# Token mixing with its output squares on ScalarE, its row sums from the residual's accumulator, and every second z copy on VectorE

## The chip, the cores and the metric

The kernel runs on one core of a Trainium2 chip. The metric is the device time of one launch in microseconds: the median of three runs before the change was 2986.4 us (2985.9 to 2986.43).

## The reference

One layer: a token mixing (WKV) with a residual, then a mixture of experts with a residual. The change touches the first only.

```python
x = x + wkv(time_decay, time_first, layernorm(x), ctx)     # x, ctx: (8, 512, 1024)
x = x + experts(layernorm(x), Wg, bg, W1, W2)

def wkv(time_decay, time_first, k, v):                     # a scan over the 512 tokens, per channel
    w, u = -exp(time_decay), time_first
    y_t = (e1 * aa + e2 * v_t) / (e1 * bb + e2)            # e1, e2: exponents made safe by a running maximum
    aa, bb = e1b * aa + e2b * v_t, e1b * bb + e2b
def layernorm(x): return (x - mean(x)) / sqrt(var(x) + 1e-5)
```

The second `layernorm` gives z, the rows that the experts read; `z @ Wg + bg` gives the routing logits. Its mean and variance are the output statistics spoken of here.

## The kernel before

`token_mixing` runs first and `feed_forward` after it, with a barrier between them; the experts need all logits. Every engine has its own program; semaphores tie them together, and each engine runs its instructions strictly in the order written.

The work is staged by batch (`b` = 0 to 7, 512 tokens, which are four tiles `t` of 128 rows) and, inside one, by chunk (`c` = 0 to 7, 128 channels). A chunk passes through the engines like this:

- TensorE (`transpose_chunk`, L627) turns exp(k) and exp(k)v into channel-major form in PSUM, one chunk ahead of the rest.
- ScalarE (`scaled_now`, L346 and L347) copies the first token and scales the rest.
- VectorE (`scan`, L457, and `combine`, L467) runs the two recurrences and gives numerator and denominator, `dn`.
- ScalarE (`reciprocal`, L321 and L323) takes 1/denominator as exp of minus a logarithm.
- GpSimd (`quotient`, L239, called q(c) below) multiplies `dn` by it.
- ScalarE (`factor`, L329) makes a correction 2 - d of the quotient's denominator, and GpSimd (`correct`, L247) multiplies it in, which gives y.
- TensorE (`transpose_y`, L638) turns y back, and VectorE (`residual`, L481) adds x: that is x1.

In ScalarE's loop for chunk c the order is: reciprocal of chunk c-1, scaled_now of chunk c+1, other work, factor of chunk c-1, a copy of z. In GpSimd's loop it is: quotient c, other work, correct c. The other work is, per batch b:

- GpSimd: four products exp(k)v for batch b+1 (`weigh_values`, L233) at c = 0, 2, 3 and 5; the Newton step of the output statistics of batch b-1 (`refined(OUT)`, L261 to L270) at c = 4; that of the input statistics of batch b+2 at c = 6.
- ScalarE: four exponentials for batch b+1 (`exp_k`, L313) at c = 0 to 3; the seeds of the output statistics (`seed`, L301 and L304) at c = 5; four normalisations of x1 to z (`normalise`, L360) at c = 6 and 7; eight copies of transposed z from PSUM (`copy_z_t`, L337), one per chunk, for batch b-2.
- VectorE: eight residuals, eight output statistics (`output_stats`, L436, with `aggregate`, L448) after chunks 1 and 4, eight input statistics after chunks 5 and 6.
- TensorE: transposes of z (`transpose_z`, L600) into one PSUM bank, `ps_z`, and the routing products (`route`, L610). A transpose into `ps_z` waits for the copy of the one before.

The last batch has no exponentials and no `weigh_values`; its own z goes through a separate tail. The first batch has no output work of a batch before it, and z copies begin with b = 2 (one at the end of b = 1).

Of the kernel before, what the change touches and what calls it, by code (L numbers as in the profile page):

```python
# [41 lines left out]
def token_mixing(nc, x, v, time_decay, time_first, w_gate, b_gate, out, z_dram, z_out, logits, ident):  # L42
# [14 lines left out]
    with ExitStack() as ctx:  # L57
# [33 lines left out]
        lg_sb = sb("lg_sb", [P, E])  # L91

# [43 lines left out]
        gate_in = sem("gate_in")  # L136
        gate_done = sem("gate_done")
# [28 lines left out]

        def wait_late(engine, b, i):
            if on_dve(b, i):
                engine.wait_ge(zt_copied_dve, late_at[b, i])
            else:  # L170
                engine.wait_ge(zt_copied, CC * (B - 2) + late_at[b, i])
# [51 lines left out]
        def _(pool):  # L223
# [28 lines left out]
            def refined(side, b, part=0, tiles=slice(0, TT)):  # L252

                def step(instruction):
                    made[0] += 1
                    instruction.then_inc(refine, 1)
                    pool.wait_ge(refine, made[0])

                seed, var_e, neg_mean, square, fix, half = (ln_tmp[:, side, k, tiles] for k in range(1, 7))
                pool.wait_ge(mv_ready[side], b + 1 + part)  # L260
                nc.gpsimd.tensor_scalar(var_e, mv[:, side, tiles, 1], LN_EPS, None, ALU.add)  # L261
                step(nc.gpsimd.tensor_scalar(neg_mean, mv[:, side, tiles, 0], -1.0, None, ALU.mult))
# [28 lines left out]
        def _(act):  # L291
# [6 lines left out]
            def seed(side, b, part=0, tiles=slice(0, TT)):  # L298

                act.wait_ge(mv_ready[side], b + 1 + part)  # L300
                nc.scalar.activation(ln_tmp[:, side, 0, tiles], mv[:, side, tiles, 1], ACT.Ln,  # L301
                                     bias=eps[:, 0:1]).then_inc(log_done[side], 1)
# [4 lines left out]
            def exp_k(b, t):  # L307

                if t == 0:
# [4 lines left out]
                                     scale=rstd[:, IN, t:t + 1]).then_inc(ek_ready, 1)  # L314

# [47 lines left out]
            def batch(b):  # L363
                for c in range(CC):
# [4 lines left out]
                    if c == 5 and b:  # L369
                        seed(OUT, b - 1)  # L370
# [61 lines left out]
        def _(dve):  # L432
# [5 lines left out]
            def input_stats(b, h):  # L438
                for t in range(TT):
# [4 lines left out]
            def aggregate(side, b, tiles=range(TT)):  # L444

                dve.wait_ge(bn_done[side], 2 * TT * b + TT + tiles[-1] + 1)
# [24 lines left out]
            def residual(b, h, t):  # L471
# [9 lines left out]
                nc.vector.tensor_tensor(x1_sb[:, t, cols], x_sb[:, b % XB, t, cols], ps_y[:, i % 2],  # L481
                                        ALU.add).then_inc(x1_ready, 1)
# [5 lines left out]

            def chunk(b, c):
                scan(b, c)  # L490
                combine(b, c)

            def batch(b):
# [7 lines left out]
                if b:  # L501
                    output_stats(b - 1, 0)
                else:
                    input_stats(1, 1)
                    aggregate(IN, 1)
                chunk(b, 2)
                if b:
                    residual(b - 1, 1, 0)
                    residual(b - 1, 1, 1)
                chunk(b, 3)  # L510
                if b:
                    residual(b - 1, 1, 2)
                    residual(b - 1, 1, 3)
                chunk(b, 4)
                if b:
                    output_stats(b - 1, 1)
                    aggregate(OUT, b - 1)
                chunk(b, 5)
                if b + 2 < B:
                    input_stats(b + 2, 0)  # L520
                chunk(b, 6)
                if b + 2 < B:
                    input_stats(b + 2, 1)
# [66 lines left out]
        def _(pe):  # L590
# [3 lines left out]
            def transpose_z(b, i):  # L594
# [3 lines left out]
                at_least(pe, zt_copied, CC * b + i)  # L598
# [5 lines left out]
            def route(b, t):  # L604

                col = E * (TT * b + t)
                for h in range(2):
                    pe.wait_ge(zt_copied, CC * b + 2 * t + h + 1)
# [1433 lines left out]
```

## Time and profile before

| | |
|---|---|
| median of three runs | 2986.4 us |
| the profiled execution | 2985.0 us |
| its span | 2983.3 us |
| token mixing | until about 417 us of the span |
| mean granted TensorE clock | 0.949 |

The profile shows one execution. A timeline row gives the start and the length of one instruction, and in brackets the idle time of its engine ahead of it with what ended that. Neighbours on one engine overlap by some 0.1 us, so that the distance between two starts, not the length, is what an instruction costs. The token mixing is short beside the experts, but the experts start when it has ended.

### The profile page before, as it was taken

To read this page: it belongs to the slowest core of one execution; us is meant where nothing else is said; L and a number is where in the kernel's file an instruction comes from. 1 tells how busy PE (TensorE), PEld (TensorE's weight loads), DVE (VectorE), ACT (ScalarE), POOL (GpSimd) and SP (SyncE) were. 2 spreads that over 40 slices of the span, in tenths; PEclk is the share of its full clock that TensorE was granted. 3 is DMA by queue.
4 is the path that set the end of the run, shared out by engine and by line. 5 is a ranking of instruction groups with operands and counts; after the bars stand their busy time and mean duration, and the time that the engine had idled before them with its cause. 6 is when DMAs were issued, how large, how long until landed. Compare 5 with 4: busy or idle time off the path is not lost.

```text
span 2983.3 us, 35190 instructions
## 1 busy us (share of the span) xinstructions
PE 2757.3 (92%) x12708; PEld 2310.0 (77%) x12708; DVE 2266.1 (76%) x2446; ACT 1384.2 (46%) x2009; POOL 1432.9 (48%) x961
## 2 busy tenths in 40 slices
PE   3577755999999999999999999999999999999997
PEld 2567744788888888888888888888888888888886
DVE  7999877876588877666778776666887766667774
ACT  5788733344454434444544344445443444444332
POOL 5989733335473343344633443446533433346333
PEclk9666767999999999999999999999999999999999
DMA  4444432456665456465754474566554744454435
GB/s 169 169 177 162 170 120 71 155 170 218 220 216 199 154 161 176 155 197 198 259 193 161 129 222 148 195 220 234 178 183 141 201 155 151 148 206 170 154 136 113
DMA packets 274649, 518.73 MB, mean 174 GB/s; under 512 B 15536, under 2 KB 124080, under 8 KB 271664
## 3 DMA queue, kind: packets, MB, share of 16 engines
q1 hardware_dynamic: 260512, 482.41, 46.8%
q0 software_dynamic: 13968, 34.08, 5.2%
q8 instruction: 103, 1.69, 0.2%
q14 instruction: 66, 0.54, 0.1%
HBM read 326.66 MB, written 189.79 MB: 173 GB/s over the span
## 4 chain that ended last, share of the span: by engine, by line
PE 80%; DVE 4%; issue 1%; POOL 0%; ACT 0%; DMA 0%; DVEq 0%; ACTq 0%; POOLq 0%
PE bank L1921 26%; PE bank L1923 26%; PE bank L1922 26%; DVE w_lo L1530 1%; DVE w_sum L1530 1%; PE bank L1914 1%; PE bank L1902 0%; DVE later_payload L1530 0%; DVE over L1530 0%; DVE counts L1573 0%; DVE hp L1530 0%; DVE later_hot L1530 0%; DVE x_lo L1530 0%; DMA raw<-z_rows,index 0%; POOL out_dram L1286 0%
## 5 line engine op out<-in xcount | busy, mean ns | idle before, releaser
L1921 PE MATMUL bank<-x_hi,w_hi 128*128 128x512 f32 x1792 | 701.2, 391 | 4.7 <-DVE hp L1530 3.4
L1923 PE MATMUL bank<-x_hi,w_lo 128*128 128x512 f32 x1792 | 697.7, 389 | 0.0
L1922 PE MATMUL bank<-x_lo,w_hi 128*128 128x512 f32 x1792 | 697.2, 389 | 0.0
L1921 PE MATMUL bank<-v_hi,h_hi 128*128 128x512 f32 x1792 | 697.1, 389 | 0.0
L1922 PE MATMUL bank<-v_lo,h_hi 128*128 128x512 f32 x1792 | 697.1, 389 | 0.0
L1923 PE MATMUL bank<-v_hi,h_lo 128*128 128x512 f32 x1792 | 697.1, 389 | 0.0
L1530 DVE TENSOR_TENSOR h_lo<-h_lo,h_hi 128x1024 fp32r<-128x1024 f32 x224 | 343.2, 1532 | 200.5 <-ACT h_hi L1354 200.1
L1354 ACT CAST h_hi<-h_lo 128x1024 fp32r<-128x1024 f32 x224 | 235.6, 1052 | 537.8 <-DMA h_lo<-h_rows 530.5
L1921 PEld LDWEIGHTS bank<-x_hi,w_hi 128*128 128x128 f32 x1792 | 336.4, 188 | 77.2 <-ACT w_hi L1330 4.4
L1923 PEld LDWEIGHTS bank<-x_hi,w_lo 128*128 128x128 f32 x1792 | 336.4, 188 | 70.5
L1922 PEld LDWEIGHTS bank<-v_lo,h_hi 128*128 128x128 f32 x1792 | 336.4, 188 | 70.1
L1923 PEld LDWEIGHTS bank<-v_hi,h_lo 128*128 128x128 f32 x1792 | 336.4, 188 | 69.6
L1921 PEld LDWEIGHTS bank<-v_hi,h_hi 128*128 128x128 f32 x1792 | 336.4, 188 | 69.6
L1922 PEld LDWEIGHTS bank<-x_lo,w_hi 128*128 128x128 f32 x1792 | 336.6, 188 | 68.2
L1251 POOL TENSOR_TENSOR hs<-hp 128x512 f32<-128x512 f32 x64 | 87.3, 1364 | 617.9 <-ACT hp L1375 617.9
L1530 DVE TENSOR_TENSOR w_lo<-w_sum,w_hi 128x512 fp32r<-128x512 f32 x256 | 222.0, 883 | 123.3 <-ACT w_hi L1330 123.3
L1820 DVE SCALAR_TENSOR_TENSOR c<-bank,weight,c 128x512 f32<-128x512 f32 x384 | 270.1, 742 | 51.1 <-PE bank L1923 50.8
L1277 POOL TENSOR_TENSOR ta<-b 128x512 f32<-128x512 f32 x48 | 75.1, 1597 | 439.7 <-DVE v_lo L1530 439.7
L1372 ACT ACTIVATE hp<-hp 128x512 f32<-128x512 f32 x192 | 121.1, 633 | 338.8 <-DVE hp L1530 338.8
L1366 ACT COPY kept<-bank 128x512 f32<-128x512 f32 x192 | 112.7, 587 | 298.2 <-PE bank L1923 298.2
L1530 DVE TENSOR_TENSOR w_lo<-raw,w_hi 128x512 fp32r<-128x512 f32 x192 | 143.1, 745 | 135.2 <-ACT w_hi L1330 135.2
L1530 DVE TENSOR_TENSOR w_sum<-raw 128x512 f32<-128x512 f32 x128 | 187.1, 1500 | 20.3 <-issue 7.7
(207 smaller groups left out, 4124.6 us busy)
## 6 DMA issues: line engine op xcount, KB each, us to landing
h_lo<-h_rows SPq DMA_DIRECT2D x224, 512.0 KB, 4.1
raw<-in_L_ffn_W_dram SPq DMA_DIRECT2D x64, 1024.0 KB, 5.4
h_rows<-hs SPq DMA_DIRECT2D x64, 1024.0 KB, 4.4
b<-in_L_ffn_W_dram SPq DMA_DIRECT2D x120, 512.0 KB, 6.1
h_rows<-hp SPq DMA_DIRECT2D x64, 768.0 KB, 3.4
x_lo<-x_cols SPq DMA_DIRECT2D x21, 1024.0 KB, 8.2
x_sb<-in_x_dram SPq DMA_DIRECT2D x32, 512.0 KB, 4.7
v_sb<-in_ctx_dram SPq DMA_DIRECT2D x32, 512.0 KB, 9.4
```

The source lines that it names most:

```text
L1251: nc.gpsimd.tensor_tensor(hs[:, 0], h21, h22, ALU.add).then_inc(h_sum_done, 1)
L1277: nc.gpsimd.tensor_tensor(out[:, r], left[:, r], right[:, r], ALU.subtract).then_inc(t_done, 1)
L1354: nc.scalar.copy(h_slot[ml % 4][0][:], h_slot[ml % 4][1][:].bitcast(F32)).then_inc(h_hi_done, 1)
L1366: nc.scalar.copy(kept[:, j], bank[4 * (n % 2) + (0, 1, 0)[j]][:]).then_inc(kept_done, 1)
L1372: nc.scalar.activation(hp[:, j], hp[:, j], ACT.Gelu).then_inc(gelu_done, 1)
L1530: return nc.vector.tensor_tensor(o, a, b, op)
L1820: nc.vector.scalar_tensor_tensor(target, y_bank(g, i, t)[:], weight[:, e, s:s + 1], target, ALU.mult, ALU.add).then_inc(y_dve, 1)
L1914: last = nc.tensor.transpose(quad_bank(j)[:, c * P:(c + 1) * P], rows0[:, j // 2, k * P:(k + 1) * P], ident[:])
L1921: nc.tensor.matmul(out, lh, rh, start=first, stop=False, skip_group_check=True)
L1922: nc.tensor.matmul(out, lh, rl, start=False, stop=False, skip_group_check=True)
L1923: return nc.tensor.matmul(out, ll, rh, start=False, stop=stop, skip_group_check=True)
```

## The change

It moves the output statistics of batches 0 to 6 off VectorE's statistics instructions. The residual becomes a `scalar_tensor_tensor` whose accumulator sums its row of 512; a new `mean` on VectorE adds the two half sums and divides by -1024; a new `square` on ScalarE squares x1 minus the mean over 1024 columns and sums them into the variance. The seed and the Newton step read these sums. The Newton step moves from chunk 4 to chunk 5 and loses one of its seven instructions. The third residual of the second half comes one chunk earlier, ahead of chunk 3; the input statistics are spread over chunks 4 to 6. On VectorE, z copies 1, 3, 5 and 7 stand between scans and product (`combine`) of the same chunk, and ScalarE keeps copies 0, 2, 4 and 6. The last batch keeps its statistics.

```diff
@@ GpSimd, refined @@
+                if side == OUT and b != B - 1:
+                    neg_mean = mean_of[:, b % 2, 1, tiles]
+                    pool.wait_ge(squared, TT * (b + 1))
+                    pool.wait_ge(mean_ready, b + 1)
+                    step(nc.gpsimd.tensor_scalar(var_e, square_sum[:, b % 2, tiles], 1.0 / C, LN_EPS, ALU.mult, ALU.add))
...
-                    if b and c == 4:
+                    if b and c == 5:
                         refined(OUT, b - 1)
@@ ScalarE @@
+            def square(b, t):
+
+                act.wait_ge(mean_ready, b + 1)
+                at_least(act, squared, TT * b + t - 1)
+                at_least(act, ln_ready[OUT], b - 1)
+                nc.scalar.activation(squares[:, t % 2], x1_sb[:, t], ACT.Square, bias=mean_of[:, b % 2, 1, t:t + 1],
+                                     accum_out=square_sum[:, b % 2, t:t + 1]).then_inc(squared, 1)
...
-                    if c == 5 and b:
-                        seed(OUT, b - 1)
...
-                    if c in (6, 7) and b:
-                        normalise(b - 1, 2 * (c - 6))
+                    if c == 7 and b:
+                        normalise(b - 1, 2)
                     if before[0] >= 0:
                         factor(*before)
+                    if c in (4, 5) and b:
+                        square(b - 1, 2 * (c - 4))
+                        square(b - 1, 2 * (c - 4) + 1)
+                    if c == 5 and b:
+                        seed(OUT, b - 1)
+                    if c == 6 and b:
+                        normalise(b - 1, 0)
                     if c in (6, 7) and b:
                         normalise(b - 1, 2 * (c - 6) + 1)
...
-                    if c <= 6 and b >= 2:
+                    if c in (1, 3, 5) and b >= 2:
                         copy_z_t(b - 2, c + 1)
@@ VectorE @@
+                nc.vector.scalar_tensor_tensor(x1_sb[:, t, cols], x_sb[:, b % XB, t, cols], 1.0, ps_y[:, i % 2],
+                                               ALU.mult, ALU.add,
+                                               accum_out=row_sum[:, b % 2, h, t:t + 1]).then_inc(x1_ready, 1)
+
+            def mean(b):
...
+                nc.vector.tensor_tensor(mean_of[:, b % 2, 0], row_sum[:, b % 2, 0], row_sum[:, b % 2, 1],
+                                        ALU.add).then_inc(half_mean, 1)
+                dve.wait_ge(half_mean, b + 1)
+                nc.vector.tensor_scalar(mean_of[:, b % 2, 1], mean_of[:, b % 2, 0], -1.0 / C, None,
+                                        ALU.mult).then_inc(mean_ready, 1)
...
             def chunk(b, c):
                 scan(b, c)
+                if b >= 2 and c in (1, 3, 5, 7):
+                    copy_z_t(b - 2, c)
                 combine(b, c)
...
                 chunk(b, 1)
-                if b:
-                    output_stats(b - 1, 0)
...
                     residual(b - 1, 1, 0)
                     residual(b - 1, 1, 1)
+                    residual(b - 1, 1, 2)
                 chunk(b, 3)
                 if b:
-                    residual(b - 1, 1, 2)
                     residual(b - 1, 1, 3)
+                    mean(b - 1)
                 chunk(b, 4)
-                if b:
-                    output_stats(b - 1, 1)
-                    aggregate(OUT, b - 1)
+                if b + 2 < B:
+                    input_stats(b + 2, 0, range(0, 2))
...
@@ TensorE @@
-                at_least(pe, zt_copied, CC * b + i)
+                if i:
+                    wait_copied(pe, b, i - 1)
...
```

Three places in the order of the instructions, all in a middle batch. On ScalarE, from the factor of chunk 3 to the reciprocal that follows the next factor (`dn<-dn,two` is the factor, `recip<-dn` the first half of a reciprocal, `ln_tmp` the seed). Before:

```order
L329 ACTIVATE dn<-dn,two 128x512
L337 COPY z_t<-ps_z 128x512
L321 ACTIVATE recip<-dn 128x512
L323 ACTIVATE recip<-recip 128x512
L301 ACTIVATE ln_tmp<-mv,eps 128x4
L304 ACTIVATE ln_tmp<-ln_tmp 128x4
L346 COPY dn<-ps_dn 128x2
L347 ACTIVATE now<-ps_dn,scale_b 128x1024
L329 ACTIVATE dn<-dn,two 128x512
L337 COPY z_t<-ps_z 128x512
L321 ACTIVATE recip<-dn 128x512
```

Now, the same stretch:

```order
L362 ACTIVATE dn<-dn,two 128x512
L346 ACTIVATE squares,square_sum<-x1_sb,mean_of 128x1024 x2
L354 ACTIVATE recip<-dn 128x512
L356 ACTIVATE recip<-recip 128x512
L379 COPY dn<-ps_dn 128x2
L380 ACTIVATE now<-ps_dn,scale_b 128x1024
L362 ACTIVATE dn<-dn,two 128x512
L346 ACTIVATE squares,square_sum<-x1_sb,mean_of 128x1024 x2
L322 ACTIVATE ln_tmp<-square_sum,eps 128x4
L329 ACTIVATE ln_tmp<-ln_tmp 128x4
L370 COPY z_t<-ps_z 128x512
L354 ACTIVATE recip<-dn 128x512
```

After each of two factors there now stand two squares in front of the next reciprocal, and the seed has moved from ahead of `now` to behind the second pair.

On GpSimd, from the quotient of chunk 4 (`dn<-dn,recip`) to the correction of chunk 5 (`y_sb<-dn`). Before:

```order
L239 TENSOR_TENSOR dn<-dn,recip 128x1024
L261 TENSOR_SCALAR ln_tmp<-mv 128x4
L262 TENSOR_SCALAR ln_tmp<-mv 128x4
L264 TENSOR_TENSOR ln_tmp<-ln_tmp 128x4
L265 TENSOR_TENSOR ln_tmp<-ln_tmp 128x4
L266 TENSOR_SCALAR ln_tmp<-ln_tmp 128x4
L269 TENSOR_TENSOR rstd<-ln_tmp 128x4
L270 TENSOR_TENSOR shift<-ln_tmp,rstd 128x4
L247 TENSOR_TENSOR y_sb<-dn 128x512
L239 TENSOR_TENSOR dn<-dn,recip 128x1024
L233 TENSOR_TENSOR v_sb<-ek,v_sb 128x1024
L247 TENSOR_TENSOR y_sb<-dn 128x512
```

Now:

```order
L253 TENSOR_TENSOR dn<-dn,recip 128x1024
L261 TENSOR_TENSOR y_sb<-dn 128x512
L253 TENSOR_TENSOR dn<-dn,recip 128x1024
L278 TENSOR_SCALAR ln_tmp<-square_sum 128x4
L284 TENSOR_TENSOR ln_tmp<-ln_tmp 128x4
L285 TENSOR_TENSOR ln_tmp<-ln_tmp 128x4
L286 TENSOR_SCALAR ln_tmp<-ln_tmp 128x4
L289 TENSOR_TENSOR rstd<-ln_tmp 128x4
L290 TENSOR_TENSOR shift<-mean_of,rstd 128x4
L247 TENSOR_TENSOR v_sb<-ek,v_sb 128x1024
L261 TENSOR_TENSOR y_sb<-dn 128x512
```

The Newton step has left the place between quotient and correction of chunk 4, where now nothing stands, and sits in chunk 5 beside the product `v_sb<-ek,v_sb`.

On VectorE, chunks 1 to 3 (`ps_dn<-decay,ps_dn` are the scans, `dn<-...` the product, `x1_sb<-x_sb,ps_y` a residual). Before:

```order
L457 SCALAR_TENSOR_TENSOR ps_dn<-decay,ps_dn 128x512 x2
L467 SCALAR_TENSOR_TENSOR dn<-ps_dn,scale_a,now 128x2x511
L436 BN_STATS bn<-x1_sb 128x6 x4
L457 SCALAR_TENSOR_TENSOR ps_dn<-decay,ps_dn 128x512 x2
L467 SCALAR_TENSOR_TENSOR dn<-ps_dn,scale_a,now 128x2x511
L481 TENSOR_TENSOR x1_sb<-x_sb,ps_y 128x512 x2
L457 SCALAR_TENSOR_TENSOR ps_dn<-decay,ps_dn 128x512 x2
L467 SCALAR_TENSOR_TENSOR dn<-ps_dn,scale_a,now 128x2x511
L481 TENSOR_TENSOR x1_sb<-x_sb,ps_y 128x512 x2
```

Now:

```order
L495 SCALAR_TENSOR_TENSOR ps_dn<-decay,ps_dn 128x512 x2
L548 COPY z_t<-ps_z 128x512
L505 SCALAR_TENSOR_TENSOR dn<-ps_dn,scale_a,now 128x2x511
L495 SCALAR_TENSOR_TENSOR ps_dn<-decay,ps_dn 128x512 x2
L505 SCALAR_TENSOR_TENSOR dn<-ps_dn,scale_a,now 128x2x511
L524 SCALAR_TENSOR_TENSOR x1_sb,row_sum<-x_sb,ps_y 128x512 x3
L495 SCALAR_TENSOR_TENSOR ps_dn<-decay,ps_dn 128x512 x2
L548 COPY z_t<-ps_z 128x512
L505 SCALAR_TENSOR_TENSOR dn<-ps_dn,scale_a,now 128x2x511
L524 SCALAR_TENSOR_TENSOR x1_sb,row_sum<-x_sb,ps_y 128x512
```

The four statistics after chunk 1 are gone, a copy stands between scans and product of chunks 1 and 3, and three residuals instead of two come ahead of chunk 3.

## Rows read from the trace of the kernel before

**Rows 1.** Engine busy time in one middle batch (window view, columns in its first line):

```profile
core 0: us, PE busy (x) PEld busy (x) DVE busy (x) ACT busy (x) POOL busy (x), PEclk, DMA share, GB/s
...
225.80:271.94 46.14, 35.73 (x205) 34.17 (x205) 42.86 (x55) 37.34 (x61) 40.85 (x35) 0.70 0.50 183
```

**Rows 2.** Waits in the token mixing (total us, times, longest us):

```profile
ACT dn L329 <- POOL dn L239: 66.5, 52, 2.9
...
POOL dn L239 <- ACT recip L323: 33.3, 25, 18.4
...
ACT dn L346 <- PE ps_dn L627: 15.7, 10, 5.4
...
ACT recip L321 <- DVE dn L467: 3.6, 2, 2.1
```

**Rows 3.** Timeline of GpSimd, one middle batch (start, length, engine, line, operation, idle before):

```profile
231.68 2.35 POOL L239 TENSOR_TENSOR dn<-dn,recip 128x1024 f32<-128x1024 f32 x1
...
233.99 2.35 POOL L233 TENSOR_TENSOR v_sb<-ek,v_sb 128x1024 f32<-128x1024 f32 x1
...
236.30 1.29 POOL L247 TENSOR_TENSOR y_sb<-dn 128x512 f32<-128x512 f32 x1
...
237.54 2.35 POOL L239 TENSOR_TENSOR dn<-dn,recip 128x1024 f32<-128x1024 f32 x1
...
239.97 0.23 POOL L261 TENSOR_SCALAR ln_tmp<-mv 128x4 f32<-128x4 f32 x1
...
241.70 0.20 POOL L270 TENSOR_TENSOR shift<-ln_tmp,rstd 128x4 f32<-128x4 f32 x1
...
243.09 2.35 POOL L239 TENSOR_TENSOR dn<-dn,recip 128x1024 f32<-128x1024 f32 x1
...
249.07 2.37 POOL L239 TENSOR_TENSOR dn<-dn,recip 128x1024 f32<-128x1024 f32 x1
...
261.18 2.37 POOL L239 TENSOR_TENSOR dn<-dn,recip 128x1024 f32<-128x1024 f32 x1 [0.33 <-ACT recip L323]
...
267.06 2.38 POOL L239 TENSOR_TENSOR dn<-dn,recip 128x1024 f32<-128x1024 f32 x1
...
271.94 2.37 POOL L239 TENSOR_TENSOR dn<-dn,recip 128x1024 f32<-128x1024 f32 x1 [0.32 <-ACT recip L323]
```

**Rows 4.** Timeline of ScalarE in the same batch:

```profile
236.36 0.28 ACT L301 ACTIVATE ln_tmp<-mv,eps 128x4 f32<-128x4 f32 x1
...
236.79 0.14 ACT L346 COPY dn<-ps_dn 128x2 f32<-128x2 f32 x1
...
269.47 0.72 ACT L329 ACTIVATE dn<-dn,two 128x512 f32<-128x512 f32 x1 [1.09 <-POOL dn L239]
...
270.10 0.57 ACT L337 COPY z_t<-ps_z 128x512 f32<-128x512 f32 x1
...
270.56 0.63 ACT L321 ACTIVATE recip<-dn 128x512 f32<-128x512 f32 x1
```

**Rows 5.** ScalarE instructions by form in the token mixing (busy us, mean ns, idle before):

```profile
L347 ACT ACTIVATE now<-ps_dn,scale_b 128x1024 f32<-128x1024 f32 x64 | 71.7, 1120 | 0.0
...
L360 ACT ACTIVATE z_sb<-x_sb,shift,rstd 128x1024 f32<-128x1024 f32 x28 | 34.5, 1232 | 0.0
...
L346 ACT COPY dn<-ps_dn 128x2 f32<-128x2 f32 x64 | 9.5, 149 | 15.9 <-PE ps_dn L627 15.7
```

**Rows 6.** VectorE instructions by form in the token mixing, same columns:

```profile
L436 DVE BATCH_NORM_STATS2 bn<-x_sb 128x6 f32<-128x512 f32 x128 | 79.0, 679 | 4.4 <-DMA x_sb<-in_x_dram 4.4
...
L481 DVE TENSOR_TENSOR x_sb<-x_sb,ps_y 128x512 f32<-128x512 f32 x64 | 41.2, 679 | 5.6 <-PE ps_y L638 5.2 <-ACT z_sb L360 0.2
...
L563 DVE SCALAR_TENSOR_TENSOR v_sb<-ek,v_sb 128x1024 f32<-128x1024 f32 x4 | 7.9, 2056 | 3.9 <-ACT ek L360 3.9
...
L448 DVE BATCH_NORM_AGGREGATE mv<-bn 128x2 f32<-128x12 f32 x64 | 6.9, 169 | 0.6
...
L548 DVE COPY z_t<-ps_dn 128x512 f32<-128x512 f32 x4 | 2.6, 683 | 0.9 <-PE ps_dn L679 0.9
```

**Rows 7.** Timeline of GpSimd in the last batch:

```profile
370.23 2.36 POOL L239 TENSOR_TENSOR dn<-dn,recip 128x1024 f32<-128x1024 f32 x1 [2.83 <-ACT recip L323]
```

More of the change, by code:

```diff
@@ L91, in token_mixing @@
         lg_sb = sb("lg_sb", [P, E])
+        row_sum = sb("row_sum", [P, 2, 2, TT])
+        mean_of = sb("mean_of", [P, 2, 2, TT])
+        square_sum = sb("square_sum", [P, 2, TT])
+        squares = sb("squares", [P, 2, C], BF16)
         ps_dn = ps("ps_dn", [P, 2, 2, T])
@@ L136, in token_mixing @@
         gate_in = sem("gate_in")
+        half_mean = sem("half_mean")
+        mean_ready = sem("mean_ready")
+        squared = sem("squared")
         gate_done = sem("gate_done")
@@ L165, in late_tile, with wait_copied @@
             return PE_TILES[j] if b == B - 1 else j
+        def wait_copied(engine, b, i):
+            if i % 2:
+                engine.wait_ge(zt_copied_dve, CC // 2 * b + i // 2 + 1)
+            else:
+                engine.wait_ge(zt_copied, CC // 2 * b + i // 2 + 1)
         def wait_late(engine, b, i):
             if on_dve(b, i):
-                engine.wait_ge(zt_copied_dve, late_at[b, i])
+                engine.wait_ge(zt_copied_dve, CC // 2 * (B - 2) + late_at[b, i])
             else:
-                engine.wait_ge(zt_copied, CC * (B - 2) + late_at[b, i])
+                engine.wait_ge(zt_copied, CC // 2 * (B - 2) + late_at[b, i])
         block = ctx.enter_context(nc.Block())
@@ L259, in refined @@
                 seed, var_e, neg_mean, square, fix, half = (ln_tmp[:, side, k, tiles] for k in range(1, 7))
-                pool.wait_ge(mv_ready[side], b + 1 + part)
-                nc.gpsimd.tensor_scalar(var_e, mv[:, side, tiles, 1], LN_EPS, None, ALU.add)
-                step(nc.gpsimd.tensor_scalar(neg_mean, mv[:, side, tiles, 0], -1.0, None, ALU.mult))
+                if side == OUT and b != B - 1:
[3 more added lines that the diff above has]
+                    step(nc.gpsimd.tensor_scalar(var_e, square_sum[:, b % 2, tiles], 1.0 / C, LN_EPS, ALU.mult, ALU.add))
+                else:
+                    pool.wait_ge(mv_ready[side], (1 if side == OUT else b + 1) + part)
+                    nc.gpsimd.tensor_scalar(var_e, mv[:, side, tiles, 1], LN_EPS, None, ALU.add)
+                    step(nc.gpsimd.tensor_scalar(neg_mean, mv[:, side, tiles, 0], -1.0, None, ALU.mult))
                 pool.wait_ge(seed_ready[side], b + 1 + part)
@@ L298, in seed @@
             def seed(side, b, part=0, tiles=slice(0, TT)):
-                act.wait_ge(mv_ready[side], b + 1 + part)
-                nc.scalar.activation(ln_tmp[:, side, 0, tiles], mv[:, side, tiles, 1], ACT.Ln,
-                                     bias=eps[:, 0:1]).then_inc(log_done[side], 1)
+                if side == OUT and b != B - 1:
+                    act.wait_ge(squared, TT * (b + 1))
+                    nc.scalar.activation(ln_tmp[:, side, 0, tiles], square_sum[:, b % 2, tiles], ACT.Ln,
+                                         bias=eps[:, 0:1], scale=1.0 / C).then_inc(log_done[side], 1)
+                else:
+                    act.wait_ge(mv_ready[side], (1 if side == OUT else b + 1) + part)
+                    nc.scalar.activation(ln_tmp[:, side, 0, tiles], mv[:, side, tiles, 1], ACT.Ln,
+                                         bias=eps[:, 0:1]).then_inc(log_done[side], 1)
                 act.wait_ge(log_done[side], b + 1 + part)
@@ L436, in stats_of, with input_stats @@
                 nc.vector.bn_stats(bn[:, side, t, h], src[:, t, h * HALF:(h + 1) * HALF]).then_inc(bn_done[side], 1)
-            def input_stats(b, h):
-                for t in range(TT):
+            def input_stats(b, h, tiles=range(TT)):
+                for t in tiles:
                     if h == 0:
@@ L444, in aggregate @@
             def aggregate(side, b, tiles=range(TT)):
-                dve.wait_ge(bn_done[side], 2 * TT * b + TT + tiles[-1] + 1)
+                dve.wait_ge(bn_done[side], 2 * TT * (0 if side == OUT else b) + TT + tiles[-1] + 1)
                 for t in tiles:
@@ L487, in output_stats, with copy_z_t @@
                     stats_of(OUT, x1_sb, t, h)
+            def copy_z_t(b, i):
+                t, h = i // 2, i % 2
+                dve.wait_ge(zt_ready, CC * b + i + 1)
+                at_least(dve, lg_done, TT * b + t - 1)
+                nc.vector.tensor_copy(z_t[:, t % 2, 4 * h:4 * h + 4].rearrange("p c n -> p (c n)"),
+                                      ps_z[:]).then_inc(zt_copied_dve, 1)
             def chunk(b, c):
                 scan(b, c)
+                if b >= 2 and c in (1, 3, 5, 7):
+                    copy_z_t(b - 2, c)
                 combine(b, c)
@@ L500, in batch @@
                 chunk(b, 1)
-                if b:
-                    output_stats(b - 1, 0)
-                else:
+                if b == 0:
                     input_stats(1, 1)
@@ L596, in transpose_z @@
                 pe.wait_ge(z_ready, TT * b + t + 1)
-                at_least(pe, zt_copied, CC * b + i)
+                if i:
+                    wait_copied(pe, b, i - 1)
+                elif b:
+                    wait_copied(pe, b - 1, CC - 1)
                 for c in range(4):
@@ L607, in route @@
                 for h in range(2):
[L608 removed]
+                    wait_copied(pe, b, 2 * t + h)
                     for c in range(4 * h, 4 * h + 4):
```

16 lines of the change are left out of this document (12 added, 4 removed).

## The prediction

> **What bounds the kernel now.** I read the window view first. One middle batch takes 46.14 us, and in it VectorE is busy 42.86, GpSimd 40.85, ScalarE 37.34 and TensorE 35.73 us [rows 1]. VectorE is the fullest, but four engines lie within 10 us of one another, so occupancy alone doesn't say which of them a batch waits for. That is asked of the list of waits. There the reader is to look at who ends whose wait around the reciprocal and the quotient. ScalarE's factor waited 66.5 us in total for GpSimd's quotient, and GpSimd's quotient 33.3 us for ScalarE's reciprocal (18.4 of it once, at the start), but ScalarE's reciprocal waited for VectorE's product 3.6 us in all, twice [rows 2]. So VectorE's results lie ready when ScalarE comes to them, and ScalarE and GpSimd wait for each other.
>
> The timeline of GpSimd shows that loop. From quotient 3 to quotient 4 it is 5.86 us: quotient 2.31, product exp(k)v 2.31, correction 1.24, one behind the other, no gap. From 4 to 5 it is 5.55 us with the Newton step between, and from 5 to 6 it is 5.98 [rows 3]. Where nothing stands between quotient and correction (1 to 2) it is 4.88 us, and there the round goes over ScalarE: quotient at 267.06, factor at 269.47 (2.41 later), z copy, reciprocal, next quotient at 271.94 (2.47 later) [rows 3, 4]. The copy takes 0.46 us of that from start to start [rows 4]. Without it ScalarE's round would be 4.42. So a chunk takes the longer of two things: GpSimd's own work, or 4.42 us plus all that ScalarE has between a factor and the next reciprocal. A batch that becomes longer moves the end one for one, since the experts start when token mixing has ended.
>
> **The change part by part.**
>
> *The squares.* Two follow the factor at c = 4 and two at c = 5, so they stand in the ScalarE round, before the reciprocal that GpSimd waits for next. No row has this operation with its sum. A normalisation, 1024 columns as well, takes 1.232 us [rows 5]; ScalarE starts the next instruction about 0.1 us before the end of one (factor at 269.47, 0.72 long, copy at 270.10 [rows 4]), which makes 1.13 each. One end: a square costs what the scaled copy of 1024 columns costs, 1.12 less 0.1, and its sum nothing, 2.04 for two. The other: the sum is read out by an instruction of its own as long as the smallest here, 0.149 us [rows 5], 2.56 for two. I take 2.26, since the normalisation is the nearest row.
>
> Quotient 3 to 4: 4.42 + 2.26 = 6.68 us on ScalarE's side, against 5.86 of GpSimd work: **+0.82**.
>
> Quotient 4 to 5: the seed also stands behind the squares now. It took 0.43 us (236.36 to 236.79 [rows 4]), and I allow 0.10 for its wait for the last sum. The z copy of c = 5 stays, 0.46. So 4.42 + 2.26 + 0.53 + 0.46 = 7.67, against 5.55: **+2.12**. GpSimd's only work beside it is the correction: the Newton step that filled this place has gone to c = 5.
>
> Quotient 5 to 6: normalisations 0 and 1 stand before the next reciprocal and wait for the Newton step, which only now begins behind quotient 5. At c = 4 it ended 4.36 us after its quotient's start (237.54 to 241.70, and 0.20 [rows 3]); with one instruction fewer, of some 0.29 (seven in 1.73 plus 0.20 us), that is 4.07. Two normalisations add 2.26, reciprocal to quotient 1.38 (270.56 to 271.94 [rows 3, 4]): 7.71 us. GpSimd's own work there, 4.07 + 2.31 + 1.24 = 7.62, hides under it. Against 5.98: **+1.73**.
>
> *The z copies.* ScalarE's rounds at c = 0 and c = 2 lose one. GpSimd's idle time before the quotients there, 0.33 and 0.32 us [rows 3], can go, no more, because its own work then ends last: **-0.65**. At c = 4 and c = 6 the loss of the copy is already in the sums above.
>
> *VectorE.* A batch drops eight statistics of 0.679 and four aggregations of 0.169 us, and gains four copies of 0.683 and two small instructions like an aggregation: -5.43 - 0.68 + 2.73 + 0.34 = -3.0 us. The residual with an accumulator has no row; between the plain one, 0.679, and half of the 1024 columns that a summing product takes in 2.056 us, 1.03 [rows 6], it adds 0 to 2.8 us. VectorE's balance is therefore -3.0 to -0.2 us, and I count it as nothing, because its results lie ready (3.6 us in two waits [rows 2]). What covers its new waits is the same lead. The copy ahead of the product holds the product up by 0.68, the residual ahead of chunk 3 holds scan 3 up until TensorE has turned its tile, and both are followed by a reciprocal that comes later in any case.
>
> This is where the Trainium skill speaks against my view. Its page "Perfetto Trace Analysis", section "Identifying the Most-Contended Engine", calls the engine with the highest occupancy the most contended and says to optimise it first. By that rule the sum would be a gain, since VectorE has the highest occupancy and is relieved. The trace doesn't bear it out: the waits name two emptier engines.
>
> *The sum.* A middle batch (b = 2 to 6) gains 0.82 + 2.12 + 1.73 - 0.65 = 4.02 us, five of them 20.1. Batch 1 has no z copies at these places: 4.67 - 0.46 = 4.2. In batch 7 no product covers chunk 3, so its first step is 6.68 - 4.88 = 1.80, which makes 5.65 - 0.65. But there quotient 3 waited 2.83 us [rows 7], 2.5 more than usual, on a row of TensorE work that follows VectorE's residuals. These come earlier by four statistics less a copy, 4 x 0.6 - 0.6 = 1.8 us: 3.2 is left. Together 20.1 + 4.2 + 3.2 = 27.5 us. On the profiled 2985.0 us that is 3012.5. This execution stands 1.4 under the median of 2986.4, which I add: **3014 us**, 0.9% slower. Bounds of a square alone (14 pairs, -0.22 to +0.30) give -3 to +4.
>
> **The rivals.**
>
> *Faster: VectorE sets the batch.* The place is the product that the reciprocal reads. If the reciprocal follows VectorE's lead and not the quotient, each of seven batches shortens by the middle of VectorE's balance, 1.6 us: -11, so 2975. It decides where ScalarE idles in front of a reciprocal for lack of a product. For it speaks the occupancy, 42.86 of 46.14 [rows 1], against it 3.6 us of such waiting [rows 2]. Chance 0.07.
>
> *No change: the squares are covered.* They are 14 pairs, 32 us, and ScalarE has 66.5 us of waiting for quotients [rows 2] to put them in. It would need squares that start before the factor or a GpSimd that is late anyway; only the 0.65 of copies would then show, six times, -4, which gives 2982 to 2987. Against it: covering at c = 4 allows a pair 5.86 - 4.42 = 1.44 us, less than any row allows. Chance 0.07.
>
> *Given back at the batch's head.* ScalarE's first copy of a chunk waits for TensorE, 15.7 us in ten waits, 5.4 of it once [rows 2]; the rest is some 10 us. If copies on two engines free TensorE earlier there, most of it goes, -9 on the forecast: 3005. Against it: the transposes at the head come behind GpSimd's fourth product, which moves along with the delay. Chance 0.10.
>
> *More loss: one z bank, two copiers.* Each z transpose and routing product now waits in turn for VectorE and ScalarE, and TensorE runs everything else in order behind it. If this makes every batch with z copies lose what the last one lost at quotient 3, 2.5 us [rows 7], six of them add 15: 3029. For it: VectorE comes to copy 1 only after scan 1, where ScalarE had copied a little sooner. Chance 0.12.
>
> **How the numbers follow.** The forecast, 3007 to 3022, has 0.64. The range 3000 to 3035 takes in the two rivals that end slower, with the bounds of a square on either side; outside lie the first two rivals and a tail, under 0.2 together. A measurement of this kernel can tell about 0.2%, 6 us, from no change. Faster than that: 0.07; within it: 0.07; slower: 0.64 + 0.10 + 0.12 = 0.86.
>
> **What would show it.** In the profile after, a middle batch of about 50 us; GpSimd's distances 3 to 4, 4 to 5 and 5 to 6 near 6.7, 7.7 and 7.7 us; GpSimd idle some 0.8 us before quotient 4 and 3 before quotient 5, released by ScalarE's reciprocal. I am wrong if those distances are unchanged, if reciprocals wait for VectorE's product, or if a middle batch is under 46 us.

## The result and the profile after

The changed kernel took 3012.57 us (median; 3009.92 to 3021.26), the kernel before 2986.41 us in the runs beside it: a ratio of 1.0092, 95% interval 1.0070 to 1.0114. The forecast was 3014. The profiled execution took 3014.63 us with a span of 3012.9; that of before 2985.0 and 2983.3.

First the window view of the kernel after: two middle batches, and the tail from the last quotient to the start of the experts.

```profile
core 0: us, PE busy (x) PEld busy (x) DVE busy (x) ACT busy (x) POOL busy (x), PEclk, DMA share, GB/s
224.13:273.51 49.38, 34.19 (x193) 32.70 (x193) 43.26 (x59) 39.99 (x65) 40.63 (x35) 0.69 0.45 167
273.51:323.52 50.01, 33.67 (x193) 31.90 (x193) 44.48 (x59) 39.87 (x65) 40.65 (x34) 0.69 0.48 173
...
414.48:449.27 34.79, 33.19 (x172) 32.54 (x172) 17.48 (x30) 11.59 (x19) 6.47 (x16) 0.56 0.44 177
```

A middle batch now takes 49 to 50 us instead of 46.14 [rows 1], and ScalarE is busy 40.0 instead of 37.3. VectorE is not relieved: 43.3 and 44.5, where the kernel before has 42.86 in [rows 1] and 43.2 to 43.6 in the batches 2 to 5, cut like these from quotient 0 to quotient 0. The tail took 34.79 us at a mean granted clock of 0.56 (TensorE's clock as a share of its full 2.4 GHz). The same stretch of the kernel before, in the same view and with the same 172 groups on TensorE:

```profile
392.12:417.90 25.78, 23.65 (x172) 22.99 (x172) 17.60 (x31) 11.41 (x19) 6.52 (x17) 0.79 0.60 239
```

Here it took 25.78 us, at 0.79. I take the time apart by these marks, the starts of GpSimd's quotients. Quotient 0 of batch 1, before and after:

```profile
78.37 2.38 POOL L239 TENSOR_TENSOR dn<-dn,recip 128x1024 f32<-128x1024 f32 x1
...
75.90 2.36 POOL L253 TENSOR_TENSOR dn<-dn,recip 128x1024 f32<-128x1024 f32 x1
```

Up to batch 1 the kernel after is 2.5 us ahead. Over the batches 1 to 7 (from quotient 0 of batch 1 to quotient 7 of batch 7) it takes 338.6 us against 313.8: **+24.8**. The tail adds 9.0, and the experts take 1.8 less. Together +29.6, which is the difference of the two spans.

Second, who waits for whom (token mixing; total us, times, longest us):

```profile
ACT dn L362 <- POOL dn L253: 64.4, 51, 2.9
...
POOL dn L253 <- ACT recip L356: 54.0, 26, 16.5
...
ACT dn L379 <- PE ps_dn L695: 16.0, 11, 5.1
...
ACT recip L354 <- DVE dn L505: 3.6, 2, 2.1
...
ACT z_t L370 <- PE ps_z L668: 0.2, 1, 0.2
```

ScalarE's factor still waits for GpSimd's quotient as it did [rows 2], the reciprocal still waits for VectorE's product 3.6 us in two waits, and GpSimd's quotient now waits 54.0 us for ScalarE's reciprocal instead of 33.3. Most of the loss shows there, on the loop of those two engines.

Third, GpSimd's timeline in a middle batch, quotients 3 to 6 (start, length, engine, line, operation, idle before); it answers to [rows 3]:

```profile
240.61 2.33 POOL L253 TENSOR_TENSOR dn<-dn,recip 128x1024 f32<-128x1024 f32 x1
...
247.23 2.36 POOL L253 TENSOR_TENSOR dn<-dn,recip 128x1024 f32<-128x1024 f32 x1 [0.73 <-ACT recip L356]
...
254.91 2.36 POOL L253 TENSOR_TENSOR dn<-dn,recip 128x1024 f32<-128x1024 f32 x1 [3.17 <-ACT recip L356]
...
262.62 2.35 POOL L253 TENSOR_TENSOR dn<-dn,recip 128x1024 f32<-128x1024 f32 x1
```

From 3 to 4 it is 6.62 us, from 4 to 5 7.68, from 5 to 6 7.71. GpSimd idles 0.73 us before quotient 4 and 3.17 before quotient 5, both times until ScalarE's reciprocal comes.

What ScalarE does meanwhile, in its timeline from the factor of c = 5 on (against [rows 4]):

```profile
249.62 0.72 ACT L362 ACTIVATE dn<-dn,two 128x512 f32<-128x512 f32 x1 [1.40 <-POOL dn L253]
250.24 1.13 ACT L346 ACTIVATE squares<-x_sb,mean_of 128x1024 bf16<-128x1024 f32 x1
...
251.38 1.13 ACT L346 ACTIVATE squares<-x_sb,mean_of 128x1024 bf16<-128x1024 f32 x1
...
252.63 0.30 ACT L322 ACTIVATE ln_tmp<-square_sum,eps 128x4 f32<-128x4 f32 x1
...
253.08 0.57 ACT L370 COPY z_t<-ps_z 128x512 f32<-128x512 f32 x1
253.54 0.63 ACT L354 ACTIVATE recip<-dn 128x512 f32<-128x512 f32 x1
```

Between factor and reciprocal stand two squares, the seed and the z copy. From the start of the one to the start of the other it is 3.92 us (249.62 to 253.54); in [rows 4], with a copy alone between them, it was 1.09 (269.47 to 270.56).

### The profile page after: what moved, and what is told of

The parts are those of the page before. It is cut to its first block, busy times and chain, and to the rows that moved or that the text cites. A ratio compares the mean times of both kernels' runs of the same rounds, so it can differ in the third digit from the quotient of the medians.

```text
span 3012.9 us, 35288 instructions
## 1 busy us (share of the span) xinstructions
PE 2766.8 (92%) x12708; PEld 2318.0 (77%) x12708; DVE 2262.0 (75%) x2456; ACT 1405.8 (47%) x2041; POOL 1428.6 (47%) x954
## 4 chain that ended last, share of the span: by engine, by line
PE 78%; DVE 4%; issue 1%; POOL 1%; DMA 0%; ACT 0%; DVEq 0%; ACTq 0%; POOLq 0%
PE bank L1989 25%; PE bank L1991 25%; PE bank L1990 25%; DVE w_sum L1598 1%; DVE w_lo L1598 1%; PE bank L1982 1%; POOL out_dram L1354 1%; PE bank L1970 0%; DVE later_payload L1598 0%; DVE over L1598 0%; DVE counts L1641 0%; DVE hp L1598 0%; DVE later_hot L1598 0%; DMA h_lo<-h_rows 0%; DVE x_lo L1598 0%
```

## The experiments

The change has three parts: the squares, the moved Newton step, the copies on VectorE. The step (e9) and the copies (e2) were tried alone; the squares never without the moved step, but with it and without the copies (e5), shortened (e3) and in another place (e4). Two runs test the rival that VectorE sets the batch and the mis-sized last batch, and two follow surprises. Distances are from quotient to quotient in a middle batch unless another is named. The kernel before had medians of 2985.8, 2988.0 and 2988.3 us beside e1 to e4, e5 to e8, and e9; each ratio is to the runs beside it, and not quite the quotient of the two medians.

**e1: VectorE relieved, nothing else.** Of the kernel before, the statistics of the residual read 32 columns of each half instead of 512, except in the last batch.

```diff
-                    stats_of(OUT, x1_sb, t, h)
+                    if b == B - 1:
+                        stats_of(OUT, x1_sb, t, h)
+                    else:
+                        nc.vector.bn_stats(bn[:, OUT, t, h],
+                                           x1_sb[:, t, h * HALF:h * HALF + 32]).then_inc(bn_done[OUT], 1)
```

> The kernel before, with the output statistics of batches 0 to 6 taken over 32 columns of each half instead of 512 (this leaves out most of that sum, nothing else is touched). VectorE is relieved by 8 x 0.5 = 4 us a batch, more than the change relieved it by, and no other engine gets anything. Theory (ScalarE and GpSimd set the batch): the distances from quotient to quotient stay as they were, 46 us a middle batch; only the last batch may gain up to 3 us, where TensorE waited for the residuals: 2983 to 2987. Rival (VectorE sets the batch): 4 us in each of seven batches, 2958; half of that, 2972, if VectorE binds in half the chunks.

Measured: 2982.79 us, ratio 0.9992 (0.9982 to 1.0001). A middle batch in the window view (columns as above):

```profile
223.28:269.54 46.26, 34.49 (x193) 32.57 (x192) 40.05 (x56) 37.19 (x62) 40.89 (x35) 0.70 0.51 182
```

and two of its waits:

```profile
DVE ps_dn L457 <- ACT now L347: 45.1, 42, 2.6
...
ACT recip L321 <- DVE dn L467: 3.6, 2, 2.1
```

The first of them in the kernel before:

```profile
DVE ps_dn L457 <- ACT now L347: 23.8, 18, 2.5
```

VectorE is busy 2.8 us less than in [rows 1] (3.5 less in the mean of the batches 2 to 5, from quotient 0 to quotient 0) and the batch is as long as before. What VectorE got it spends waiting for ScalarE (45.1 us in 42 waits instead of 23.8 in 18), and the reciprocal's wait for its product is what it was. So VectorE does not set the middle batches. Only in the last batch, from quotient 2 to quotient 3, did the relief bring something: 4.86 us instead of 8.01. By the Trainium skill, "Perfetto Trace Analysis", section "Identifying the Most-Contended Engine", the engine with the highest occupancy was the one to relieve first; this measurement speaks against that rule in this loop.

**e9: the moved Newton step alone.** Of the kernel before, the step goes from c = 4 to c = 5, and normalisation 0 behind the factor of c = 6. No squares, no other copies.

```diff
-                    if b and c == 4:
+                    if b and c == 5:
                         refined(OUT, b - 1)
...
-                    if c in (6, 7) and b:
-                        normalise(b - 1, 2 * (c - 6))
+                    if c == 7 and b:
+                        normalise(b - 1, 2)
                     if before[0] >= 0:
                         factor(*before)
+                    if c == 6 and b:
+                        normalise(b - 1, 0)
```

> The kernel before with only the Newton step of the output statistics moved from chunk 4 to chunk 5 and normalisation 0 behind the factor, as the change has them; statistics on VectorE, no squares, all copies on ScalarE. Theory: quotient 4 to 5 falls from 5.55 to 4.9, with nothing left between quotient and correction, and 5 to 6 rises from 5.98 to 4.36 + 2.26 + 0.46 + 1.38 = 8.5, because two normalisations and a copy now stand between the end of the step and the next reciprocal: +1.8 a batch, 12 in seven, 2998. Rival (the step costs the same wherever it stands, GpSimd has its work to do either way): distances 4 to 6 in sum as before, 11.5, and 2986.

Measured: 3000.48 us, ratio 1.0038 (1.0025 to 1.0051). Quotients 4, 5 and 6 on GpSimd:

```profile
240.66 2.37 POOL L239 TENSOR_TENSOR dn<-dn,recip 128x1024 f32<-128x1024 f32 x1
...
245.53 2.37 POOL L239 TENSOR_TENSOR dn<-dn,recip 128x1024 f32<-128x1024 f32 x1 [0.32 <-ACT recip L323]
...
254.06 2.35 POOL L239 TENSOR_TENSOR dn<-dn,recip 128x1024 f32<-128x1024 f32 x1 [0.60 <-ACT recip L323]
```

4 to 5 is 4.87 us, the bare ScalarE round; 5 to 6 is 8.53. Together 13.4 against the 11.53 of before. The step filled a gap at c = 4 that stays empty without it, and at c = 5 it is in the way. It costs 1.9 us over these two distances in a middle batch, with not one square in the kernel. In all it is 12 us by the medians, and 7.8 in the trace over the batches 1 to 7 (321.6 us against 313.8); by how much single executions differ in that sum is told in the next section.

**e3: squares over 128 of the 1024 columns**, all else as in the changed kernel.

```diff
-                nc.scalar.activation(squares[:, t % 2], x1_sb[:, t], ACT.Square, bias=mean_of[:, b % 2, 1, t:t + 1],
+                nc.scalar.activation(squares[:, t % 2, 0:P], x1_sb[:, t, 0:P], ACT.Square, bias=mean_of[:, b % 2, 1, t:t + 1],
```

> The changed kernel with the squares over 128 of 1024 columns (leaves out most of the variance's sum). A square falls from 1.13 to 0.38 us. Theory: the time of the squares lies in the round that GpSimd waits for, so quotient 3 to 4 falls from 6.62 to GpSimd's own 5.86, 4 to 5 from 7.69 to about 6.2, 5 to 6 stays at 7.7, and a middle batch is 2.2 us shorter; six batches and 3 in the last: -16 us against the changed kernel's 3012.6, 2996. Rival (the loss comes from the waits of VectorE and TensorE, the squares lie in idle time): 3012, distances as in the changed kernel.

Measured: 2995.35 us, ratio 1.0032 (1.0019 to 1.0045). Quotients 3 to 6 on GpSimd:

```profile
236.72 2.36 POOL L253 TENSOR_TENSOR dn<-dn,recip 128x1024 f32<-128x1024 f32 x1
...
242.57 2.37 POOL L253 TENSOR_TENSOR dn<-dn,recip 128x1024 f32<-128x1024 f32 x1
...
248.78 2.37 POOL L253 TENSOR_TENSOR dn<-dn,recip 128x1024 f32<-128x1024 f32 x1 [1.67 <-ACT recip L356]
...
256.50 2.36 POOL L253 TENSOR_TENSOR dn<-dn,recip 128x1024 f32<-128x1024 f32 x1
```

With short squares 3 to 4 falls back to 5.85 and 4 to 5 to 6.21; 5 to 6 stays at 7.72, because that distance belongs to the Newton step and the normalisations.

**e4: the squares ahead of the factor**, of the changed kernel.

```diff
-                    if before[0] >= 0:
-                        factor(*before)
                     if c in (4, 5) and b:
                         square(b - 1, 2 * (c - 4))
                         square(b - 1, 2 * (c - 4) + 1)
+                    if before[0] >= 0:
+                        factor(*before)
```

> The changed kernel with the two squares of c = 4 and of c = 5 ahead of the factor instead of behind it, where ScalarE waits 1.4 us (2.0 to 2.2 before the change) for the quotient. Same work on every engine. Theory: the squares fall into that wait, quotient 3 to 4 goes to 5.86 and 4 to 5 to 5.4 to 5.7, 5 to 6 stays at 7.7 because of the Newton step and the two normalisations behind it: a middle batch 2.8 us shorter, 2 to 3 us in the last, -19 us, 2994. Rival (ScalarE has no room, its total work is what costs): within 5 us of the changed kernel's 3012.6.

Measured: 2992.09 us, ratio 1.0021 (1.0010 to 1.0032). Quotients 3 to 6 on GpSimd:

```profile
231.33 2.36 POOL L253 TENSOR_TENSOR dn<-dn,recip 128x1024 f32<-128x1024 f32 x1
...
237.20 2.37 POOL L253 TENSOR_TENSOR dn<-dn,recip 128x1024 f32<-128x1024 f32 x1
...
242.52 2.37 POOL L253 TENSOR_TENSOR dn<-dn,recip 128x1024 f32<-128x1024 f32 x1 [0.77 <-ACT recip L356]
...
250.25 2.37 POOL L253 TENSOR_TENSOR dn<-dn,recip 128x1024 f32<-128x1024 f32 x1
```

and the factor of c = 5 on ScalarE:

```profile
239.60 0.72 ACT L362 ACTIVATE dn<-dn,two 128x512 f32<-128x512 f32 x1 [0.38 <-POOL dn L253]
```

The same 28 squares now cost nothing at 3 to 4 (5.87) and 2.4 us less at 4 to 5 (5.32 against 7.68; one middle batch has 6.56): they run while ScalarE would have waited for the quotient, and of that wait 0.38 us is left instead of 1.40. This takes 20 us off the changed kernel. So the rival "the squares are covered" was wrong only through the place where they stand.

**e5: squares and Newton step, the z copies all back on ScalarE.**

```diff
-                    if c in (1, 3, 5) and b >= 2:
+                    if c <= 6 and b >= 2:
                         copy_z_t(b - 2, c + 1)
...
                 scan(b, c)
-                if b >= 2 and c in (1, 3, 5, 7):
-                    copy_z_t(b - 2, c)
                 combine(b, c)
```

> The changed kernel with all eight z copies back on ScalarE, one a chunk; squares, sums and Newton step as in the change. Theory: copies again stand in ScalarE's rounds of chunks 4 and 6, 0.46 us each, and the 0.65 of a batch's gain is gone: quotient 3 to 4 at 7.1, 4 to 5 at 7.7, 5 to 6 at 8.2, 1 to 2 at 4.9; a middle batch 1.6 us longer than the changed kernel's, together +9, 3022. Rival (interleaved copies cost TensorE waits that the change pays): shorter than the changed kernel, under 3010.

Measured: 3024.01 us, ratio 1.0116 (1.0092 to 1.0141). Quotients 3 to 6 on GpSimd:

```profile
243.43 2.35 POOL L250 TENSOR_TENSOR dn<-dn,recip 128x1024 f32<-128x1024 f32 x1
...
250.54 2.36 POOL L250 TENSOR_TENSOR dn<-dn,recip 128x1024 f32<-128x1024 f32 x1 [1.20 <-ACT recip L353]
...
258.24 2.35 POOL L250 TENSOR_TENSOR dn<-dn,recip 128x1024 f32<-128x1024 f32 x1 [3.17 <-ACT recip L353]
...
266.42 2.36 POOL L250 TENSOR_TENSOR dn<-dn,recip 128x1024 f32<-128x1024 f32 x1 [0.61 <-ACT recip L353]
```

3 to 4 and 5 to 6 grow by 0.49 and 0.47 us over the changed kernel, 1 to 2 is back at 4.86. So inside the change a copy that leaves ScalarE is worth its 0.46 us. The batches 1 to 7 take 346.7 us together, against 338.6 in the changed kernel: the copies give back 8 us of its loss.

**e2: the copies on VectorE alone**, of the kernel before.

```diff
-                    if c <= 6 and b >= 2:
+                    if c in (1, 3, 5) and b >= 2:
                         copy_z_t(b - 2, c + 1)
...
                 scan(b, c)
+                if b >= 2 and c in (1, 3, 5, 7):
+                    copy_z_t(b - 2, c)
                 combine(b, c)
```

> The kernel before with only the move of z copies 1, 3, 5 and 7 to VectorE, between scans and product; statistics, residual and Newton step as before. VectorE gets 4 x 0.68 = 2.7 us a batch more work, ScalarE 1.9 us less. Theory: GpSimd's idle 0.33 and 0.32 us before two quotients a batch goes, and 0.1 between quotients 5 and 6, in six batches: -4 us, 2982, with quotient 1 to 2 at 4.5 instead of 4.88. Rival (VectorE sets the batch): +2.7 in six batches, 3002. Rival (one z bank, two copiers): ScalarE waits for TensorE's z transposes, up to +15, 3001, with GpSimd idle over 1 us before quotients 2 or 4.

Measured: 2986.67 us, ratio 1.0005 (0.9996 to 1.0013): a miss, the expected gain of 4 us is not in the total. In the trace 1 to 2 fell to 4.50 us as expected, and the batches 1 to 7 together to 311.2, 2.5 less than before; but 2 to 3 came to 7.03 in one batch and 6 to 7 to 6.55 in two. One of its waits tells of them:

```profile
ACT z_t L344 <- PE ps_z L620: 7.1, 8, 2.4
```

ScalarE's own z copies now wait for TensorE's transposes into the one z bank, 7.1 us in eight waits, where the kernel before has 2.8 in two and the changed kernel 0.2 in one (last row of its waits above). This is the rival of one bank and two copiers. It is real, but small, and the changed kernel escapes it. The length of its squares is not the reason, for with short squares (e3) these waits are 1.0 us in two; which part of the change spares it no run tells apart.

**e6: the last batch's order alone**, of the kernel before: four statistics go from behind chunk 1 to behind chunk 4, in the last batch only.

```diff
                 chunk(b, 1)
-                if b:
+                if b and b != B - 1:
                     output_stats(b - 1, 0)
-                else:
+                elif b == 0:
...
                 chunk(b, 4)
+                if b == B - 1:
+                    output_stats(b - 1, 0)
```

> The kernel before with one reorder: in the last batch alone VectorE takes the output statistics of the first halves after chunk 4, together with those of the second halves, instead of after chunk 1. No work added or removed. Theory, after the run with thin statistics, where the last batch lost 3.1 us and no other batch anything: the residuals that TensorE waits for come 2.4 us earlier, quotient 2 to 3 falls from 8.0 to about 5, -3 us, 2983. Rival (the gain there came from less VectorE work, not from its place): 2986.

Measured: 2986.22 us, ratio 0.9988 (0.9973 to 1.0002). GpSimd's quotients 2 and 3 of the last batch:

```profile
364.70 2.35 POOL L239 TENSOR_TENSOR dn<-dn,recip 128x1024 f32<-128x1024 f32 x1 [0.32 <-ACT recip L323]
...
369.55 2.34 POOL L239 TENSOR_TENSOR dn<-dn,recip 128x1024 f32<-128x1024 f32 x1 [0.33 <-ACT recip L323]
```

In the kernel before, quotient 2 of that batch and, in [rows 7], quotient 3:

```profile
362.22 2.35 POOL L239 TENSOR_TENSOR dn<-dn,recip 128x1024 f32<-128x1024 f32 x1 [0.32 <-ACT recip L323]
```

2 to 3 is 4.85 us instead of 8.01, and the wait of 2.83 [rows 7] is down to the usual 0.33, with not a statistic fewer. So the stall goes when the four statistics leave the place ahead of the residuals; e1, where they stay there and are thin, has 4.86. The change has no statistics in that place either, and its 2 to 3 of the last batch is 4.85: it gives back the same 3.2 us there. In the total, 3 us can't be told from no change.

**e8: e2 and e6 together.** Its diff is those two.

> The kernel before with z copies 1, 3, 5 and 7 on VectorE, whose quotients gave back 2.5 us in the trace, and the last batch's statistics after chunk 4. Theory: the two add up, -2.5 and -3: 2981, a fifth of a per cent under the kernel before, about as much as can be told. Rival (copies of the last batch bring back TensorE's wait): 2984 to 2986.

Measured: 2988.17 us, ratio 0.9999 (0.9986 to 1.0012): a miss. In the last batch 2 to 3 is 4.86 us, but 4 to 5 is 9.19. GpSimd there:

```profile
367.83 2.35 POOL L246 TENSOR_TENSOR dn<-dn,recip 128x1024 f32<-128x1024 f32 x1
...
377.02 2.36 POOL L246 TENSOR_TENSOR dn<-dn,recip 128x1024 f32<-128x1024 f32 x1 [3.63 <-ACT recip L330]
```

The wait of 3.63 leads to ScalarE's z copy, which waits for TensorE's transpose:

```profile
375.17 0.59 ACT L344 COPY z_t<-ps_z 128x512 f32<-128x512 f32 x1 [3.18 <-PE ps_z L622]
```

and on TensorE that transpose stands behind a routing product that waits for VectorE's z copy:

```profile
372.31 1.87 PE L632 MATMUL ps_lg<-wg_sb,z_t 128*128 128x4 f32 x8 [5.29 <-DVE z_t L501]
374.04 1.09 PE L622 MATMUL ps_z<-ident,z_sb 128*128 128x128 f32 x4
```

VectorE reached that copy only behind statistics, an aggregation and two scans. It is the mechanism of e2 again, at a worse place (3.18 us in one wait, 2.4 at most in e2), and it ate what the order had gained.

**e7: the mean in 3 + 1 columns**, of the changed kernel. It asks whether the 1983 ns of a 128x4 instruction (last section) hang on its number of columns.

```diff
-                nc.vector.tensor_scalar(mean_of[:, b % 2, 1], mean_of[:, b % 2, 0], -1.0 / C, None,
-                                        ALU.mult).then_inc(mean_ready, 1)
+                for cut in (slice(0, 3), slice(3, 4)):
+                    last = nc.vector.tensor_scalar(mean_of[:, b % 2, 1, cut], mean_of[:, b % 2, 0, cut], -1.0 / C, None,
+                                                   ALU.mult)
+                last.then_inc(mean_ready, 1)
```

> The changed kernel with the second of the mean's two instructions (128 x 4, 0.17 us long in the last batch and 2.29 in others) cut into one of three columns and one of one. [...]

Measured: 3013.03 us, ratio 1.0078 (1.0048 to 1.0108), the time of the changed kernel. The first of the two pieces (form view, as in [rows 6]):

```profile
L536 DVE TENSOR_SCALAR mean_of<-mean_of 128x3 f32<-128x3 f32 x7 | 13.9, 1982 | 0.2
```

It was expected at 0.17 us and takes 1.98: a miss. Three columns wait as long as four.

## Why the prediction was right, and where its terms were off

**Which loop sets the time: right.** The step "occupancy alone doesn't say" rested on two waits of 3.6 us. e1 is its proof: VectorE relieved by 2.8 us a batch, no gain. e2 is the other half of it: four copies more on VectorE, no loss. The faster rival falls with them.

**The square, 2.26 us a pair: right as a sum.** The forms of the kernel after:

```profile
L346 ACT ACTIVATE squares<-x_sb,mean_of 128x1024 bf16<-128x1024 f32 x28 | 31.7, 1133 | 0.0
...
L346 ACT ACTIVATION_READ_ACCUMULATOR squares<-x_sb,mean_of 128x1 f32 x28 | 5.2, 187 | 0.0
```

In the timeline a square starts 1.14 us after the one before it (250.24, 251.38). I took 1.13, from a normalisation. The square itself is shorter than that (1133 ns against 1232), and the read-out of its sum takes the difference. The low bound left the sum free and the high one charged it in full; neither holds.

**The three distances: right.** 6.68, 7.67 and 7.71 were forecast, 6.62, 7.68 and 7.71 measured. e3 and e9 show the causes apart: 3 to 4 and 4 to 5 are the squares' and move with them, 5 to 6 is the Newton step's and doesn't.

**The copies, -0.65: right in kind.** 1 to 2 fell by 0.38. The other place, at the batch's head, varies: 7 to 0 and 0 to 1 together took 11.9 to 12.2 us between middle batches before and 10.8 to 11.8 after, about 0.7 less in the mean, where I had counted 0.33. That is inside what executions differ by: in e6, whose middle batches are those of the kernel before, it took 10.9 to 12.3. So whether the rival "given back at the batch's head" happened in part is not shown; its 1.3 us a batch did not come. ScalarE's first copy still waits 16.0 us for TensorE, as in [rows 2].

**The sum over the loop: 27.5 forecast, 24.8 measured.** Batch 1 gave 3.9 (4.2), the middle five 18.5 (20.1), the last 2.4 (3.2). In the last batch the term "these come earlier by 1.8" was too small: 3.2 came back there, all of the stall (e6). I had counted what VectorE saves and not that the whole wait can go.

By the runs, over the same marks: the moved step alone is 7.8 us (e9 against before), the squares with their sums and mean add 25.1 (e5 against e9), the copies take off 8.1 (the changed kernel against e5). Each of these sums is from one execution. e7, which differs from the changed kernel only in its cut of the mean, took 341.3 us where that took 338.6, so that the 2.7 us between forecast and measured are no more than two executions of nearly one kernel differ by.

**VectorE's balance, -3.0 to -0.2: wrong, at no cost.** In the batches 2 to 5, from quotient 0 to quotient 0, it came out at -0.4 to +1.5 us, +0.8 in the mean. The step that failed is the price of the mean:

```profile
L524 DVE SCALAR_TENSOR_TENSOR x_sb<-x_sb,ps_y 128x512 f32<-128x512 f32 x56 | 37.5, 683 | 9.3 <-PE ps_y L706 4.6 <-ACT z_sb L393 3.0 <-issue 1.6
...
L535 DVE TENSOR_SCALAR mean_of<-mean_of 128x4 f32<-128x4 f32 x7 | 13.9, 1983 | 0.2
...
L532 DVE TENSOR_TENSOR mean_of<-row_sum 128x4 f32<-128x4 f32 x7 | 6.6, 940 | 0.6
```

I had put its two instructions at 0.34 us together, "like an aggregation"; they take 1.98 and 0.94 in the mean. The residuals' sums were free as at the low bound (683 ns, against 679 of the plain residual [rows 6]). VectorE's lead covered the excess: the reciprocal's wait for its product stayed at 3.6 us.

**Outside the loop: not forecast.** The profiled total agrees with 3014 partly by luck. The loop was 2.7 us under its forecast, the start 2.5 us early and the experts 1.8 shorter, against a tail that took 9.0 us more. Start and tail are not the change's: in e1 and e6, whose first batch is that of the kernel before, batch 1 began at 75.9 and 77.9 us against 78.4; and the tail took 25.7 us in e8, 31.6 in e6 and 34.8 in e9, kernels without a square, but 28.6 in e7, the changed kernel with a cut in its mean. What the change itself does is the 24.8 us of the loop, 0.8%, inside the measured interval.

Of the experiments that keep the reference's computation none is faster than the kernel before by more than can be measured; e4 is the better way to have the squares, and it loses 0.2%: the Newton step has still to come late, and 5 to 6 stays at 7.73 us against 5.98.

## What to carry to other kernels

Before work is moved to an emptier engine, ask who waits for whom: here the fullest engine had a lead, and the two that hand the quotient and the reciprocal to each other set the pace. Work added between a hand-off's release and the next hand-off costs all of its length that the other engine's own work does not cover (a pair of squares, 2.26 us long, cost 0.8 us at 3 to 4 and all of it at 4 to 5); the same work ahead of the wait is nearly free (e4). A step that is moved away leaves its old gap empty and lengthens its new place: price both (e9), and of a shared buffer ask who must empty it before the next engine can go on (e8).

## What the runs showed of the hardware that was not expected

**A tiny VectorE instruction can last as long as GpSimd's product.** In the timeline of VectorE after, the second instruction of the mean in a middle batch and in the last:

```profile
237.16 2.29 DVE L535 TENSOR_SCALAR mean_of<-mean_of 128x4 f32<-128x4 f32 x1
...
385.20 0.17 DVE L535 TENSOR_SCALAR mean_of<-mean_of 128x4 f32<-128x4 f32 x1
```

and GpSimd beside the first of them:

```profile
237.07 2.36 POOL L247 TENSOR_TENSOR v_sb<-ek,v_sb 128x1024 f32<-128x1024 f32 x1
```

The first took 2.29 us and ended at 239.45, when GpSimd's product ended (237.07 + 2.36 = 239.43). The second took 0.17: GpSimd stood idle at that time, between 384.45 (quotient 2 of the last batch, 382.10 + 2.35) and 385.35. The Trainium skill says as much in "SBUF — State Buffer", section "Who interferes with whom": VectorE and GpSimd share a pair of ports, which a scaling from SBUF to SBUF may ask for and an instruction with two SBUF inputs too, and whoever comes second is blocked until the other's instruction ends. These rows agree, and in e7 three columns wait as long as four. Which kind of use it is in either instruction, no run here tells apart.

**The tail's length goes with TensorE's granted clock.** The same 172 groups between the last quotient and the experts took 25.78 us at a mean granted clock of 0.79 and 34.79 at 0.56, means of a stretch that ran partly at 2.4 GHz (1.0) and partly at 1.2 GHz (0.5); TensorE is busy 23.65 and 33.19 us of it. The eleven profiles have four lengths of it: 25.7 to 25.8 us at 0.79, 28.5 to 28.6 at 0.68 to 0.72, 31.6 at 0.61 to 0.62, and 34.8 at 0.55 to 0.59. Kernels with and without squares stand on both sides: e1, without, and e3, e4 and e7, with them, at 28.5 to 28.6; e9, without, and e5, with them, at 34.8. Why one execution gets the higher clock there and another not, the runs don't show. It makes up to 9 us, 0.3% of the time; that it makes much of the scatter against which gains of 3 us could not be seen is likely and not shown, since only one execution of each kernel has a profile.
